# The table of normalized rows: half of its units normalized by VectorE, and the statistics at other places

## The diff under test

Units with an even number are now normalized by VectorE, in a `normal()` of its own (one `tensor_scalar` per tile, without the maximum with zero), and only those with an odd number by ScalarE. The maximum with zero is taken by ScalarE as it copies the turned rows (`copy` became an activation with Relu); for the odd units it is thus taken twice. The event that a unit is ready is one semaphore per engine. In VectorE's order the statistics and scales of batches 3 to 6 move from after the sums of units 1, 3 and 5 (and batch 3 from ahead of the units) to ahead of the sums of units 1, 3, 4 and 6; ScalarE's roots follow them, from units 3, 5, 7, 9 to units 2, 4, 5, 7.

```diff
--- before.py
+++ after.py
@@ -205,9 +205,10 @@
             "sample_steps", "less_ready", "samples_summed", "starts_set", "starts_stored", "starts_loaded"))
         x_stats, x_moments, x_rooted, x_inverse, x_scaled, x_normal, x_turned, x_copied = (sem("x_" + n) for n in (
             "stats", "moments", "rooted", "inverse", "scaled", "normal", "turned", "copied"))
-        (y_stats, y_moments, y_roots, y_inverse, y_scales, h_ready, y_transposed, y_copied, y_products,
-         y_added) = (sem("y_" + n) for n in ("stats", "moments", "roots", "inverse", "scales", "h_ready",
+        (y_stats, y_moments, y_roots, y_inverse, y_scales, y_transposed, y_copied, y_products,
+         y_added) = (sem("y_" + n) for n in ("stats", "moments", "roots", "inverse", "scales",
                                              "transposed", "copied", "products", "added"))
+        h_ready = [sem(f"h_ready_by_{e}") for e in ("vector", "scalar")]
         YB = 4
         s_x = [sem(f"x{b}_loaded") for b in range(NB)]
         y_stored = [sem(f"y_stored{u}") for u in range(YB)]
@@ -240,6 +241,12 @@
         def batch_of(u):
 
             return (u * GT + width_of(u) - 1) // BT
+
+
+        STATISTICS_AT = {1: 3, 3: 4, 4: 5, 6: 6}
+
+        def is_scalar_unit(u):
+            return u % 2 == 1
 
         def in_sem(name):
 
@@ -614,16 +621,18 @@
                     statistics(1)
                     scale(0)
                     scale(1)
+                    normal(0)
                     statistics(2)
                     scale(2)
-                    statistics(3)
-                    scale(3)
                     split_samples()
                     for u in range(NU):
+                        if u in STATISTICS_AT:
+                            statistics(STATISTICS_AT[u])
+                        if u + 2 < NU and not is_scalar_unit(u + 2):
+                            normal(u + 2)
+                        if u in STATISTICS_AT:
+                            scale(STATISTICS_AT[u])
                         add_row(u)
-                        if u in (1, 3, 5):
-                            statistics(4 + u // 2)
-                            scale(4 + u // 2)
                         if u == 2:
                             compare_highs()
                         if u == 4:
@@ -674,6 +683,17 @@
                     dve.wait_ge(y_inverse, b + 1)
                     dve.scalar_tensor_tensor(shifts[:, b, :], moments[:, b, :, 0], -1.0, scales[:, b, :], ALU.mult,
                                              ALU.mult).then_inc(y_scales, 1)
+
+                def normal(u):
+
+                    dve.wait_ge(y_scales, batch_of(u) + 1)
+                    at_least(dve, y_transposed, u - 2)
+                    for t in range(width_of(u)):
+                        tile = u * GT + t
+                        b, at = tile // BT, tile % BT
+                        last = dve.tensor_scalar(h_rows[u % 3][:, t, :], column_of(x_sb, tile), scales[:, b, at:at + 1],
+                                                 shifts[:, b, at:at + 1], ALU.mult, ALU.add)
+                    last.then_inc(h_ready[u % 2], 1)
 
                 def add_row(u):
                     dve.wait_ge(y_products, u + 1)
@@ -1185,11 +1205,11 @@
                     act.wait_ge(s_table, 1)
                     root(0)
                     root(1)
-                    root_of = {1: 2, 3: 3, 5: 4, 7: 5, 9: 6}
+                    root_of = {1: 2, **{u + 1: b for u, b in STATISTICS_AT.items()}}
                     for u in range(NU + 1):
                         if u in root_of:
                             root(root_of[u])
-                        if u < NU:
+                        if u < NU and is_scalar_unit(u):
                             normal(u)
                         if u >= 1:
                             copy_turned(u - 1)
@@ -1218,12 +1238,13 @@
                         b, at = tile // BT, tile % BT
                         last = act.activation(h_rows[u % 3][:, t, :], column_of(x_sb, tile), ACT.Relu,
                                               bias=shifts[:, b, at:at + 1], scale=scales[:, b, at:at + 1])
-                    last.then_inc(h_ready, 1)
+                    last.then_inc(h_ready[u % 2], 1)
 
                 def copy_turned(u):
                     act.wait_ge(y_transposed, u + 1)
                     w = width_of(u)
-                    act.copy(hT[:, tiles_of(u), :], y_turn[u % 2][:, 0:w * D].rearrange("p (t f) -> p t f", f=D))\
+                    act.activation(hT[:, tiles_of(u), :], y_turn[u % 2][:, 0:w * D].rearrange("p (t f) -> p t f", f=D),
+                                   ACT.Relu)\
                        .then_inc(y_copied, 1)
 
                 def root_x(n):
@@ -1361,7 +1382,7 @@
             @block.tensor
             def _(pe):
                 def turn(u):
-                    pe.wait_ge(h_ready, u + 1)
+                    pe.wait_ge(h_ready[u % 2], u // 2 + 1)
                     at_least(pe, y_copied, u - 1)
                     for t in range(width_of(u)):
                         last = pe.transpose(y_turn[u % 2][:, t * D:t * D + D], h_rows[u % 3][:, t, :], ident)
```

## The computation

```python
h = jnp.maximum(_layernorm(x, axis=-1), 0.0)            # x is 6250 x 128
# layer 0, for each of 200000 edges, sorted by dst:
msg_in = jnp.concatenate([h[src], edge_attr], axis=-1)
msg = relu(msg_in @ W_msg + b_msg)                      # y = h @ W_msg[:128] + b_msg
summed = segment_sum(msg, dst, n)                       # then mean, W_upd, layernorm, relu, residual
# layer 1: layernorm, relu, then two graph convolutions 128 -> 16 -> 128 with the same edges
```

## The kernel as it stood

| | before |
|---|---|
| time, median of 3 runs | 2147.79 us (2147.09 to 2149.69) |
| the profiled execution | 2152.12 us, its span 2150.1 us |
| busy share: TensorE, VectorE, ScalarE, GpSimd | 87%, 66%, 71%, 70% |
| chain that ended last | GpSimd 55%, issue 19%, TensorE 18%, DMA 5%, VectorE 2%, ScalarE 1% |
| mean granted TensorE clock | 0.939 |

### Profiler output for the unedited kernel

How to read it: one execution, slowest core, us unless ns; L and a number is a source line. 1 busy time by engine, 2 the same in 40 slices (tenths; PEclk the granted TensorE clock), 3 DMA queues, 4 the chain that set the end, 5 groups by cost and what they waited for, 6 DMA issues and landing times.

```text
span 2150.1 us, 56198 instructions
## 1 busy us (share of the span) xinstructions
PE 1860.6 (87%) x16333; PEld 1427.9 (66%) x16333; DVE 1411.0 (66%) x7073; ACT 1535.9 (71%) x4295; POOL 1509.9 (70%) x1574
## 2 busy tenths in 40 slices
PE   5899898988898888898888888898888888988877
PEld 4677666666666666666666666676666666666666
DVE  8578766666766666766766766666666666676521
ACT  6689877777777777777777777777777777777400
POOL 7767777777777777777777777777777777777100
PEclk9999999999999999999999999999999999999888
DMA  7345444444445445445445545446446446445894
GB/s 211 89 126 155 139 118 135 137 119 136 139 120 141 140 119 147 138 120 151 139 119 156 140 119 161 134 124 165 120 138 170 120 138 176 120 138 158 320 368 169
DMA packets 283005, 321.01 MB, mean 149 GB/s; under 512 B 158060, under 2 KB 220694, under 8 KB 282695
## 3 DMA queue, kind: packets, MB, share of 16 engines
q1 hardware_dynamic: 225656, 211.42, 32.3%
q0 software_dynamic: 50016, 102.53, 18.2%
q10 hardware_dynamic: 7022, 3.42, 0.6%
HBM read 273.05 MB, written 44.15 MB: 148 GB/s over the span
## 4 chain that ended last, share of the span: by engine, by line
POOL 55%; issue 19%; PE 18%; DMA 5%; DVE 2%; ACT 1%; POOLq 0%; DVEq 0%; ACTq 0%; SPq 0%
POOL work L590 55%; DMA work<-y_table,src_rows 4%; PE bank L1445 4%; PE bank L1437 3%; PE cell_banks L1454 3%; PE bank L1467 2%; PE cell_banks L1624 2%; PE bank L1624 1%; PE bank L1657 1%; PE bank L1486 1%; PE bank L1425 0%; PE bank L1424 0%; DVE stats L664 0%; PE bank L1560 0%; POOLq L588 0%
## 5 line engine op out<-in xcount | busy, mean ns | idle before, releaser
L590 POOL DMA_INDIRECT work<-y_table,src_rows x1531 | 1470.6, 961 | 480.8 <-issue 455.7
L837 DVE TENSOR_SCALAR cell_hot<-cell_key,cell_of 128x392 bf16<-128x392 f16 x2352 | 656.9, 334 | 21.2 <-PE cell_banks L1454 15.6
L1445 PE MATMUL bank<-work,wu_cat 128*128 128x512 f32 x766 | 453.2, 675 | 216.2 <-DMA work<-y_table,src_rows 215.3
L1437 PEld LDWEIGHTS bank<-wm_bot,work 128*128 128x128 f32 x3126 | 448.8, 208 | 205.5 <-issue 205.5
L1251 ACT ACTIVATE msgs<-bank 128x512 f32<-128x512 f32 x391 | 233.5, 597 | 383.4 <-PE bank L1445 366.9
L840 DVE TENSOR_SCALAR low_hot<-iota_b,key_low 128x128 bf16<-128x128 bf16 x2352 | 499.0, 282 | 0.0
L1454 PE MATMUL cell_banks<-cell_hot,low_hot 128*128 128x392 bf16 x2352 | 479.7, 342 | 3.4 <-DVE low_hot L840 1.7
L1437 PE MATMUL bank<-wm_bot,work 128*128 128x128 f32 x3126 | 450.3, 291 | 4.0 <-ACT msgs L1251 4.0
L1467 PEld LDWEIGHTS bank<-hot,msgs 128*128 128x128 f32 x3126 | 405.3, 193 | 30.9 <-issue 6.0
L1467 PE MATMUL bank<-hot,msgs 128*128 128x48 f32 x3126 | 388.7, 268 | 2.4 <-DVE aggT L851 2.4
L1260 ACT ACTIVATE hot<-iota,dst_loc 128x48 f32<-128x48 f32 x1531 | 383.5, 328 | 0.0
(11 more groups left out here) (249 smaller groups left out, 1346.1 us busy)
## 6 DMA issues: line engine op xcount, KB each, us to landing
work<-in_edges_T SPq DMA_DIRECT2D x195, 512.0 KB
adjacency<-cells SPq DMA_DIRECT2D x47, 784.0 KB
work<-y_table,src_rows POOLq DMA_INDIRECT x1531
keys<-in_pairs SPq DMA_DIRECT2D x784, 3.0 KB
work<-adjacency SPq DMA_DIRECT2D x15, 784.0 KB, 10.0
aggT<-adjacency SPq DMA_DIRECT2D x9, 784.0 KB, 8.5
spare<-adjacency SPq DMA_DIRECT2D x9, 784.0 KB, 9.7
hT<-adjacency SPq DMA_DIRECT2D x8, 784.0 KB, 8.9
```

Of the source, the lines that this page charges most:

```text
L590: pool.indirect_dma_start(gathered[n][:, t, :], None, table[:, :], bass.IndirectOffsetOnAxis(ap=src_rows[:, q, n * GT + t:n * GT + t + 1], ...
L837: dve.tensor_scalar(cell_hot[:, w % HB, t, :], cell_key[:, :], cell_of[:, q, w, t:t + 1], None, ALU.is_equal)
L1437: last = pe.matmul(pm[n % 2][:, t * D:t * D + D], edge_in[:, at:at + P], wm_bot[:, :], start=t == 0, stop=False)
L1445: pe.matmul(pm[n % 2][:, 0:c * D], ident, gathered[n][:, 0:c, :].rearrange("p t f -> p (t f)"), start=False, stop=True).then_inc(joined, 1)
```

## Timing with the edit

Change in run time: +1.0%.

| | before | after |
|---|---|---|
| time, median | 2148.74 us (2147.09 to 2151.25) | 2170.11 us (2167.66 to 2178.60) |
| ratio | | 1.010, 95% interval 1.0082 to 1.0119 |
| span of the profiled execution | 2150.1 us | 2176.5 us (the slowest of the four runs) |
| ScalarE begins with the gathered rows | 46.60 us | 65.17 us |
| first gather of a y row on GpSimd | 55.73 us | 74.30 us |

A forecast was written before the change was run, and what follows sets the result against it. VectorE was taken to bound the table of y, whose end opens the rest. Added work of 5 us plus 2.7 us more idling made about 8 us later: 2155.5 us, between 2151.0 and 2159.5, slower at 0.81.

The forecast's parts named there:

- VectorE, with hardly any idle time, bounds the table, and ScalarE's saved time brings nothing: Table of y, 12.71 to 46.60 us: VectorE idles only 5.35 us; ScalarE gives up about 10 us of normalizations.
- A shift of the table reaches the end of the program: From ScalarE's first normalization of gathered rows at 46.60 us, waits chain into iteration 0's products; about 8 us later, all on the path.
- 25 normalizations cost VectorE 25 x 0.2 = 5 us: In the table, 25 of 49 normalizations move to VectorE, priced at the statistics' 0.21 us per tile: 5 us more.
- VectorE's idle time grows by 2.7 us, from 5.35 to some 8: In the table, new waits behind the moved statistics total 8 us of VectorE idling instead of 5.35, adding 2.7.
- Waits of 1.1, 1.1, 2 and 2 us: VectorE's waits at the four units with moved statistics, for root, copy and products; at two also four normalizations (1.65 us).
- The some 2 us forecast at the first units: VectorE's idle time at the table's first units, some 2 us, counted within the 8 us of idling.
- the sum of the four waits: Per unit: root 0.3, copy 0.57, products 0.97, at two units normalizations 1.65 us, less what VectorE's scaling and normalizing fill.
- The way out, that the new work falls into the present waits: VectorE's normalizations fit its present waits; gathered rows still start at 46.6 us, time 2147.8 us; not slower.

## Review

### Why the kernel got slower by more than was predicted

The main cause of the 21.4 us (2148.74 to 2170.11 us) is the order in which ScalarE meets its waits: the root of a new batch of statistics stands ahead of the copy that VectorE's next sums need, while VectorE computes that batch's statistics right ahead of those sums. So VectorE stands still until root, copy and products, and at two units a normalization and a turn, are through. As VectorE's time goes, of the 18.57 us by which the table of y ended later 11.74 are idle time and 6.83 added work. With only the four roots put behind the copies, the table ended 11.7 us earlier than in the changed kernel, and the kernel took 2155.69 us beside 2150.19 of the kernel before in the same runs. With the new order alone, and no work moved to VectorE, it took 2172.85 us; with the work moved and the old order, 2157.83 us.

Point by point:

- *VectorE, with hardly any idle time, bounds the table, and ScalarE's saved time brings nothing.* Right for the kernel before and for the saved time: ScalarE's busy time fell by 8.5 us, from 26.33 to 17.84, and the table ended later. In the changed kernel VectorE itself idled for 17.09 of 52.46 us; what set the pace there was the round over the engines.
- *A shift of the table reaches the end of the program.* Right. The start of the gathered rows moved by 18.57 us, GpSimd's first gather from `y_table` by as much (55.73 to 74.30 us), and the time by 21.4. The same held with the new order alone (start 20.2 us later, kernel 22.7 us slower than before), the moved work alone (7.1 and 7.6), the change with spare products in TensorE's waits (13.8 and 15.0) and the change with the roots behind the copies (6.9 and 5.5). The changed kernel's 2.8 us beyond the shift are within the scatter of its runs (2167.66 to 2178.60); they were not followed further.
- *25 normalizations cost VectorE 25 x 0.2 = 5 us.* Too small. They were priced by the statistics' pass over the same tile, 10.1/49 = 0.21 us; they took 6.9/25 = 0.28 us, and VectorE's busy time grew by 6.83 us in all.
- *VectorE's idle time grows by 2.7 us, from 5.35 to some 8.* This is the step that failed: the mechanism was right and the term mis-sized. The idle time grew by 11.74 us, to 17.09. Waits of 1.1, 1.1, 2 and 2 us were forecast for root, copy and products at units 1, 3, 4 and 6, ahead of whose sums the statistics now stand; they were 1.94, 2.59, 3.48 and 3.47 (in the first two 0.37 for the root), together 5.3 us more. The some 2 us forecast at the first units came about (2.27). Another 3.35 us stood nowhere in the sum: 2.25 ahead of the sums of units 7, 8 and 9, and some 1.1 in gaps for which the trace names no wait. Why units 7 to 9 wait was not followed.
- *What the sum of the four waits left out: for the most part TensorE's clock.* The sum took the products of a unit at 0.97 us, from a stretch with a granted clock of 1.00, that is 2.4 GHz. But the waits leave TensorE idle for 4.5 to 4.6 us at units 3, 4 and 6, and behind that it ran at the lower level, 1.2 GHz: the mean clock granted from 30 to 40 us was 0.58, a turn took 1.12 us instead of 0.6 to 0.7 and the products of a unit 1.7 to 2.1 instead of 0.9 to 1.0. The Trainium skill says the same in "TensorE: Matmul & The Clock Gate", Part 1: the gate passes half of the pulses to an idle engine and all of them to a busy one; this trace agrees, with the numbers above.
- *What that clock made of the four waits.* At unit 3 the products' 2.09 us instead of 0.97 make 1.12 of the 1.49 us by which the wait was longer than forecast. At unit 4 the sum had also left out the turn, which TensorE must make ahead of the products because it comes first in its order. But the copy (0.57 us in the sum) ran beside the turn, so that a turn of 0.6 to 0.7 us would have changed the sum little; the turn of 1.12 us and products of 1.71 make 1.29 of the 1.48 us there. With spare products in TensorE's waits the clock granted was 1.00 until 40 us, and the waits at units 1, 3 and 4, counted in the same way, were 1.67, 1.67 and 2.29 us, much nearer to the forecast; VectorE idled for 10.6 us ahead of its sums instead of 15.1, and the table ended 4.8 us earlier. The slow TensorE cost time where VectorE waited for it: with the roots behind the copies it was slow in part of the table too (mean granted clock 0.87), but the four waits for products were gone.
- *The way out, that the new work falls into the present waits.* It did not come about. Even with the waits of before (5.8 us idle, with the roots put back behind the copies) the added work stayed on the path.

Of the 14.6 us between forecast (2155.5) and measurement (2170.1), about 9.1 are thus idle time, 1.8 added work, 2.8 stand beyond the shift, and 0.9 lie in the median of the kernel before.

The two parts of the change do not add up: the order alone moved the start of the gathered rows by 20.2 us and the assignment alone by 7.1, both together by 18.6. With every unit on ScalarE a normalization stands between root and copy at all four units, and each wait is 4.0 us; with the even units on VectorE only two of the four have it. Under the new order, the work moved to VectorE thus cost nothing more.

### What to carry to other kernels

On engines that run in program order, ask of every wait what stands behind it that somebody needs now: an instruction that waits for new data (here a root) belongs behind the one that releases the others (here the copy). When work moves from one engine to another, sum the whole round that the engines make in each turn of the loop, with every instruction that stands ahead in each engine's order, and take TensorE's times at the clock that it will have after the new waits. Taking work off ScalarE bought nothing here: its 8.5 us became idle time.

### What the runs showed of the hardware

The normalization by VectorE, a `tensor_scalar` of 128 x 128 f32 with a scale and a shift per partition, took 0.28 us a tile (6.9 us for 25), more than the statistics of the same tile (0.21 us). The Trainium skill's "VectorE: DVE Perf Modes", The perf-mode tier table, lists `tensor_scalar` on f32 in SBUF among the operations that run at twice the base rate, for 2048 elements; at 128 elements with two scalars per partition it was slower than the statistics in this trace, and no run here measures the base rate or tells why.

An idle TensorE was slower afterwards, and that lengthened a chain that waited for it: 46 spare products, which added nothing to the result, made the changed kernel's table end 4.8 us earlier.
